# Fourier stage of an eight-layer network: ScalarE's square root moved from the head of one step to the middle of the step before

## The chip, the cores and the metric

The kernel is one program on one core of a Trainium2 chip. The metric is the time of one execution on the device, in microseconds; shown are the median of three runs and the range. The profile is of one execution: its span runs from the first to the last of the program's own instructions.

## The reference

The input x is 16 batches of 256 tokens of 128 features. Eight sub-layers follow one another, each `x = x + f(layernorm(x))`: attention with 16 heads of 64, a gated feed-forward, attention with 16 heads of 8, a gated feed-forward, a Fourier attention, a mixture of four attention experts, rotary attention, and a feed-forward with weights of plus and minus one. The change lies in the Fourier attention alone:

```
def _L2_attn_ref(x, Wq, Wk, Wv):
    ...
    fk = jnp.fft.rfft(k, axis=-1)
    fk = fk / (jnp.abs(fk) + EPS)
    fq = jnp.fft.rfft(q, axis=-1)
    fq = fq / (jnp.abs(fq) + EPS)
    fv = jnp.fft.rfft(v, axis=-1)
    fkv = jnp.cumsum(fk * fv, axis=-2)
    values_hat = jnp.fft.irfft(fkv * jnp.conj(fq), n=D, axis=-1)
    return x + values_hat
```

## The kernel before

The network is a chain of stages, each a block in which every engine has a program of its own, written out by hand; engines wait for each other on semaphores. `fourier_attention` is such a stage. It takes the 16 batches one after the other and is pipelined over steps: `pipeline` calls every engine's `step(s)` for `s.at` from -4 to 16. `s.has(o)` says whether batch `s.at + o` exists, and `s.n(o, per, plus)` is the semaphore count that goes with that batch. So one step works on several batches at different depths. The order within an engine is the order of the code, and an instruction that waits holds up all that stands behind it on its engine.

One batch b passes through these places (lines of the kernel before):

- TensorE L1639 projects the normalised, transposed x onto the spectra of k, q and v in one product per tile of 128 tokens (`psP`, three steps ahead).
- ScalarE L1683 and L1684 take the squares of the spectra of k and q (`square`) and copy all three out of PSUM (`kqv`), two steps ahead. VectorE L1742 adds the squares of real and imaginary part (`power`).
- ScalarE L1674 takes the square root (`size`). This is the instruction that the change moves. It stands at the head of ScalarE's step, for batch b = s.at + 1.
- VectorE L1709 adds EPS, L1711 takes the reciprocal, L1715 scales q and then k to length one in place, L1720 to L1728 multiply k by v as complex numbers (`kv`).
- TensorE L1631 transposes the scaled q (`psQ`); ScalarE L1694 copies it (`qT`). TensorE L1652 and L1653 form the running sum over tokens with a triangular matrix (`psC`); ScalarE L1696 copies it (`total`).
- The product with conj(q) is split: VectorE L1738 and L1747 make the real part (`straight`, `final`), POOL (GpSimd) L1614, L1615 and L1617 make the imaginary part (`across`, `final`).
- TensorE L1662 transforms back (`psX`), VectorE L1733 adds the result to x, and L138 takes the statistics for the next stage.

Every second step the layer norm of two more batches passes through the same engines: VectorE L307 and L312, TensorE L321, ScalarE L327.

Within one step the order is therefore, before the change:

- TensorE: psQ(s+1), psP(s+3), the layer norm's transposes in every second step, psC(s+1), psX(s).
- ScalarE: root(s+1), squares and copies(s+2), the layer norm's copy in every second step, qT(s+1), total(s+1).
- VectorE: EPS, reciprocal, scaling and products(s+1), x(s-1), straight(s), power(s+2), final(s), statistics(s-1), layer norm in every second step.
- POOL: across(s) twice, final(s).

`size` and `power` are single buffers; `kqv`, `kv`, `qT` and `total` are held twice.

Of the kernel before, what the change touches and what calls it, by code (L numbers as in the profile page):

```python
# [12 lines left out]
ACT = mybir.ActivationFunctionType  # L13
# [377 lines left out]
def pipeline(engine, plan, step):  # L391

    for at in range(-LEAD, plan.first):
        step(Step(plan, at, None))
    if plan.rounds:
        with engine.Fori(0, plan.rounds) as turns:
            for u in range(plan.unroll):
                step(Step(plan, plan.first + u, turns))
    for at in range(plan.first + plan.rounds * plan.unroll, plan.jobs + plan.drain):
        step(Step(plan, at, None))  # L400
# [1165 lines left out]
def fourier_attention(nc, m, w):  # L1566
# [5 lines left out]
    with ExitStack() as ctx:  # L1572
# [3 lines left out]
        power = sb("power", [P, 2, 2, FREQS])  # L1576
        size = sb("size", [P, 2, 2, FREQS])
# [11 lines left out]
        projected, kqv_ready, dve_step, power_ready, size_ready = (  # L1589
            sem("projected"), sem("kqv_ready"), sem("dve_step"), sem("power_ready"), sem("size_ready"))  # L1590
# [14 lines left out]
        @block.gpsimd  # L1605
        def _(pool):
            def step(s):
                if s.has(0):
                    c = s.parity(0)
                    wait_alone(pool, total_copied, s.n(0, 1, 1), pool_passed)  # L1610
                    wait_alone(pool, qT_ready, s.n(0, 1, 1), pool_passed)
                    if s.known(0, 1):
                        wait_alone(pool, out_ready, s.n(0), pool_passed)
                    pool.tensor_tensor(across[:, 0, :], total[:, c, 1, :], qT[:, c, 0, :], ALU.mult).then_inc(across_step, 1)  # L1614
                    pool.tensor_tensor(across[:, 1, :], total[:, c, 0, :], qT[:, c, 1, :], ALU.mult).then_inc(across_step, 1)  # L1615
                    wait_alone(pool, across_step, s.n(0, 2, 2), pool_passed)
                    pool.tensor_tensor(final[:, 1, :], across[:, 0, :], across[:, 1, :], ALU.subtract).then_inc(across_ready, 1)  # L1617

            pipeline(pool, plan, step)
# [47 lines left out]
        @block.scalar  # L1667
        def _(act):
            def step(s):
                if s.at == -4:  # L1670
                    norm.root(act)
                if s.has(1):
                    act.wait_ge(power_ready, s.n(1, 1, 1))
                    act.activation(size[:, :, :, :], power[:, :, :, :], ACT.Sqrt).then_inc(size_ready, 1)  # L1674
                if s.has(2):
                    c = s.parity(2)
                    act.wait_ge(projected, s.n(2, 1, 1))
                    if s.known(2, 1):
                        act.wait_ge(power_ready, s.n(2))
                    if s.known(2, 2):  # L1680
                        act.wait_ge(q_turned, s.n(2, 1, -1))
                    for t in range(2):
                        act.activation(square[:, t, :], psP[t][:, 0:2 * F2], ACT.Square)  # L1683
                        k = act.activation(kqv[:, c, t, :], psP[t][:, 0:3 * F2], ACT.Copy)  # L1684
                    k.then_inc(kqv_ready, 1)
                if s.has(4) and s.at % 2 == 0:
                    norm.keep(act, s.at // 2 + 2)
                if s.has(1):
                    c = s.parity(1)
                    act.wait_ge(q_turned, s.n(1, 1, 1))  # L1690
                    if s.known(1, 2):
                        act.wait_ge(final_ready, s.n(1, 1, -1))
                        act.wait_ge(across_ready, s.n(1, 1, -1))
                    act.activation(qT[:, c, :, :].rearrange("f i t -> f (i t)"), psQ[0:FREQS, :], ACT.Copy).then_inc(qT_ready, 1)  # L1694
                    act.wait_ge(total_ready, s.n(1, 1, 1))
                    act.activation(total[:, c, :, :].rearrange("f i t -> f (i t)"), psC[0:FREQS, :], ACT.Copy).then_inc(total_copied, 1)  # L1696

            pipeline(act, plan, step)

        @block.vector  # L1700
# [410 lines left out]
```

## Time and profile before

| | us |
|---|---|
| median of 3 runs | 2358.84 |
| range of the runs | 2354.91 to 2360.76 |
| span of the profiled execution | 2356.1 |
| Fourier stage in it, first and last instruction of VectorE | 899.9 to 1070.6 |

The profiled execution has no time of its own beside its span; the median of the runs is 2.7 us above that span. Over the whole span TensorE is busy 89%, VectorE 77%, ScalarE 62% and POOL 29% of the time. The page cuts the span into 40 slices of 59 us; the Fourier stage fills some three of them (the 16th to the 18th), and the granted clock of TensorE there is 0.7, 0.7 and 0.6 of full speed by the line PEclk, where most other slices have 0.9 or more. In a row of the timeline the numbers are the start in us from the span's start and the duration; in square brackets stands how long the engine had been idle and who released it.

### The profile page before, as it was taken

To read this page: it belongs to the slowest core of one execution; us is meant where nothing else is said; L and a number is where in the kernel's file an instruction comes from. 1 tells how busy PE (TensorE), PEld (TensorE's weight loads), DVE (VectorE), ACT (ScalarE), POOL (GpSimd) and SP (SyncE) were. 2 spreads that over 40 slices of the span, in tenths; PEclk is the share of its full clock that TensorE was granted. 3 is DMA by queue.
4 is the path that set the end of the run, shared out by engine and by line. 5 is a ranking of instruction groups with operands and counts; after the bars stand their busy time and mean duration, and the time that the engine had idled before them with its cause. 6 is when DMAs were issued, how large, how long until landed. Compare 5 with 4: busy or idle time off the path is not lost. (4 is left out here: it accounts for less than half of the span.)

```text
span 2356.1 us, 66550 instructions
## 1 busy us (share of the span) xinstructions
PE 2100.5 (89%) x21573; PEld 1247.3 (53%) x21573; DVE 1806.2 (77%) x4556; ACT 1460.9 (62%) x3730; POOL 693.0 (29%) x1221
## 2 busy tenths in 40 slices
PE   5999999986899896666899999999999988888798
PEld 4777777754455453443445555555555544444355
DVE  7878887745788645775789999999999878776563
ACT  3655565532488723322678888888888877777431
POOL 2111111101344000222343344344433455552110
PEclk9999999998699997776799999999999999999899
DMA  5000000001343000001334434443444333331000
GB/s 162 2 2 2 2 2 2 2 1 36 120 129 123 30 1 1 1 0 53 126 123 127 131 127 128 128 133 126 129 130 131 124 107 105 103 100 56 1 18 19
DMA packets 198397, 167.47 MB, mean 71 GB/s; under 512 B 15445, under 2 KB 178198, under 8 KB 198198
## 3 DMA queue, kind: packets, MB, share of 16 engines
q1 hardware_dynamic: 198198, 164.90, 22.1%
q8 instruction: 114, 1.87, 0.3%
q14 instruction: 85, 0.70, 0.1%
HBM read 85.42 MB, written 77.63 MB: 69 GB/s over the span
## 5 line engine op out<-in xcount | busy, mean ns | idle before, releaser
L831 DVE TENSOR_REDUCE a_rowmax<-a_psS 128x2 f32<-128x512 f32 x1536 | 965.2, 684 | 141.3 <-PE a_psS L596 137.2
L754 ACT ACTIVATE a_probs<-a_psT 128x512 f32<-128x512 f32 x1536 | 830.6, 601 | 228.5 <-PE a_psT L603 228.1
L596 PE MATMUL a_psS<-stackk,stackq 49*128 49x256 bf16 x3072 | 498.8, 279 | 45.2 <-DMA stackq<-a_negmaxT 14.7
L603 PE MATMUL a_psT<-stackq,stackk 51*128 51x256 bf16 x3072 | 482.4, 274 | 2.1 <-ACT a_probs L754 1.9
L645 PE MATMUL a_psO<-a_probs,values 128*32 128x256 f32 x6144 | 413.9, 387 | 1.4 <-ACT a_probs L754 1.4
L596 PEld LDWEIGHTS a_psS<-stackk,stackq 49*128 49x128 bf16 x3072 | 220.8, 95 | 295.2 <-DVE a_rowmax L831 113.8
L645 PEld LDWEIGHTS a_psO<-a_probs,values 128*32 128x32 f32 x6144 | 161.0, 109 | 146.4 <-issue 51.3
L1175 ACT ACTIVATE a_probs<-a_psS,a_negmax 128x256 f32<-128x256 f32 x256 | 121.0, 473 | 183.0 <-DVE a_negmax L1199 183.0
L603 PEld LDWEIGHTS a_psT<-stackq,stackk 51*128 51x128 bf16 x3072 | 217.5, 94 | 19.2 <-ACT a_probs L754 8.1
L1059 POOL TENSOR_TENSOR a_vr<-a_v,a_rsum 128x256 f32<-128x256 f32 x128 | 79.8, 623 | 392.1 <-DVE a_rsum L1260 371.8
L1197 DVE CUSTOM_DVE_ANT_0 a_psS<-a_psS,causal 128x256 f32<-128x256 f32 x256 | 114.8, 448 | 72.1 <-PE a_psS L1081 60.2
L953 POOL COPY a_xcur<-xT 128x256 f32 (+1 forms) x80 | 31.8, 397 | 468.9 <-ACT values L778 372.6
L982 POOL TENSOR_TENSOR a_parts<-a_rest,a_parts 128x512 bf16<-128x512 f32 x96 | 111.2, 1158 | 17.3 <-POOL a_parts L980 17.1
L992 POOL TENSOR_SCALAR a_negmax<-a_rowmax 128x16 bf16<-128x16 f32 x192 | 45.0, 252 | 232.4 <-DVE a_rowmax L831 188.7
L978 POOL TENSOR_TENSOR a_rest<-a_raw,a_parts 128x512 f32<-128x512 f32 x80 | 92.6, 1158 | 14.8 <-POOL a_parts L976 14.8
L1077 PE MATMUL a_psS<-a_qT,a_kT 64*128 64x256 f32 x512 | 90.5, 429 | 5.2 <-DVE a_qT L1208 2.9
L1177 ACT ACTIVATE a_probs<-a_psS,a_negmax 128x128 f32<-128x128 f32 x256 | 93.4, 365 | 0.0
L664 PE MATMUL a_shared<-identity,a_oT 128*128 128x128 f32 x384 | 62.2, 285 | 32.9 <-ACT a_raw L744 29.2
L1412 DVE TENSOR_TENSOR f_hidden<-f_silu,f_up 128x512 f32<-128x512 f32 x48 | 33.0, 687 | 72.9 <-ACT f_silu L1393 72.9
L1393 ACT ACTIVATE f_silu<-f_gate 128x512 f32<-128x512 f32 x48 | 28.7, 597 | 93.9 <-PE f_up L1365 93.9
L1091 PE MATMUL a_psQ<-xT,l_wq 128*64 128x256 f32 x512 | 84.1, 407 | 1.0 <-PEq L154 1.0
L1199 DVE CUSTOM_DVE_ANT_0 a_psS<-a_psS,causal 128x128 f32<-128x128 f32 x256 | 84.8, 331 | 0.0
(305 smaller groups left out, 3907.1 us busy)
## 6 DMA issues: line engine op xcount, KB each, us to landing
a_scratch<-a_parts SPq DMA_DIRECT2D x192, 192.0 KB, 2.4
stackq<-a_scratch SPq DMA_DIRECT2D x192, 192.0 KB
stackk<-a_scratch SPq DMA_DIRECT2D x192, 192.0 KB
a_scratch<-a_parts SPq DMA_DIRECT2D x192, 128.0 KB, 2.3
a_scratch<-a_parts SPq DMA_DIRECT2D x192, 64.0 KB, 1.9
stackq<-a_negmaxT SPq DMA_DIRECT2D x192, 8.0 KB
x<-in_x SPq DMA_DIRECT2D x4, 512.0 KB, 6.2
out<-x SPq DMA_DIRECT2D x8, 256.0 KB, 2.3
```

The source lines that it names most:

```text
L596: return pe.matmul(psS[score_bank(s, u)[0]][:, t * SEQ:(t + 1) * SEQ], stackq[r:r + MAX_ROW, b, pr, t * P:(t + 1) * P], stackk[r:r + MAX_R ...
L603: return pe.matmul(psT[shifted_bank(s, u)[0]][:, t * SEQ:(t + 1) * SEQ], stackk[r:r + ZERO_ROW, b, pr, t * P:(t + 1) * P], stackq[r:r + ZE ...
L645: mm = pe.matmul(psO[SLOT * j:SLOT * (j + 1), half, :], values[:, s.parity(-1), t, VALUE_AT + SLOT * (8 * i + 4 * half + j) - 9 * i:VALUE_ ...
L754: act.activation(probs[:, h, :], psT[shifted_bank(s, u)[0]][:, :], ACT.Exp, scale=of(s, off).exp_scale).then_inc(exp_done, 1)
L831: dve.tensor_reduce(rowmax[:, s.parity(1), u, :], psS[score_bank(s, u)[0]][:, :].rearrange("p (t k) -> p t k", t=2), AX_X, ALU.max).then_i ...
L978: pool.tensor_tensor(rest[:, :, :], whole, parts[:, :, 0, :], ALU.subtract).then_inc(rest_ready, 1)
L982: pool.tensor_tensor(parts[:, :, 2, :], rest[:, :, :], parts[:, :, 1, :], ALU.subtract).then_inc(parts_ready, 1)
L1077: pe.matmul(psS[a][h][:, 0:SEQ], kT[r, a, 0:P], qT[r, a, :], start=True, stop=True, tile_position=(64 * h, 0), skip_group_check=True)
L1175: act.activation(probs[:, a, h, 0:SEQ], psS[a][h][:, 0:SEQ], ACT.Exp, scale=-1.0, bias=negmax[:, a, 2 * h:2 * h + 1], accum_out=sums[:, a, ...
L1177: act.activation(probs[:, a, h, SEQ:384], psS[a][h][:, SEQ:384], ACT.Exp, scale=-1.0, bias=negmax[:, a, 2 * h + 1:2 * h + 2], accum_out=su ...
L1197: dve.tensor_tensor_reduce(out=psS[a][h][:, 0:SEQ], in0=psS[a][h][:, 0:SEQ], in1=m.causal[:, :], scale=-1.0, scalar=-NEG, op0=ALU.add, op1 ...
L1199: dve.tensor_tensor_reduce(out=psS[a][h][:, SEQ:384], in0=psS[a][h][:, SEQ:384], in1=m.causal[:, 0:P], scale=-1.0, scalar=-NEG, op0=ALU.ad ...
```

## The change

ScalarE's square root (L1674) leaves the head of the step, where it served batch s+1, and is issued behind the squares and copies of batch s+2, for that batch s+2. It now stands ahead of the layer norm's copy, of qT(s+1) and of total(s+1). It waits for `power` of batch s+2, which VectorE makes in the same step, and, since `size` is a single buffer, for the second of VectorE's seven counted operations on batch s+1, the reciprocal, which is the last to read it.

```
-                if s.has(1):
-                    act.wait_ge(power_ready, s.n(1, 1, 1))
-                    act.activation(size[:, :, :, :], power[:, :, :, :], ACT.Sqrt).then_inc(size_ready, 1)
                 if s.has(2):
                     c = s.parity(2)
                     act.wait_ge(projected, s.n(2, 1, 1))
...
                     k.then_inc(kqv_ready, 1)
+                if s.has(2):
+                    act.wait_ge(power_ready, s.n(2, 1, 1))
+                    if s.known(2, 1):
+                        act.wait_ge(dve_step, s.n(1, 7, 2))
+                    act.activation(size[:, :, :, :], power[:, :, :, :], ACT.Sqrt).then_inc(size_ready, 1)
                 if s.has(4) and s.at % 2 == 0:
                     norm.keep(act, s.at // 2 + 2)
```

No other engine's order changes. The two new lines shift the numbers of the lines behind them by two.

ScalarE in a step with the layer norm's copy, before, from the `total` that ends the step ahead of it (fft_size is the square root's output, fft_psP0 and fft_psP1 the projections of the two tiles, xT the layer norm's copy):

```order
L1696 ACTIVATE fft_total<-fft_psC 65x512
L1674 ACTIVATE fft_size<-fft_power 128x260
L1683 ACTIVATE fft_square<-fft_psP0 128x260
L1684 ACTIVATE fft_kqv<-fft_psP0 128x390
L1683 ACTIVATE fft_square<-fft_psP1 128x260
L1684 ACTIVATE fft_kqv<-fft_psP1 128x390
L327 ACTIVATE xT<-fft_turned1 128x512
L1694 ACTIVATE fft_qT<-fft_psQ 65x512
L1696 ACTIVATE fft_total<-fft_psC 65x512
```

The square root stands right behind the `total` of the step before. The same stretch in the changed kernel:

```order
L1698 ACTIVATE fft_total<-fft_psC 65x512
L1680 ACTIVATE fft_square<-fft_psP0 128x260
L1681 ACTIVATE fft_kqv<-fft_psP0 128x390
L1680 ACTIVATE fft_square<-fft_psP1 128x260
L1681 ACTIVATE fft_kqv<-fft_psP1 128x390
L1687 ACTIVATE fft_size<-fft_power 128x260
L327 ACTIVATE xT<-fft_turned1 128x512
L1696 ACTIVATE fft_qT<-fft_psQ 65x512
L1698 ACTIVATE fft_total<-fft_psC 65x512
```

Between `total` and the square root now stand the four operations that read the projections, and three that wait for TensorE stand behind it. At the start of the stage the difference is this (ScalarE, from the first squares on):

```order
-L1683 ACTIVATE fft_square<-fft_psP0 128x260
-L1684 ACTIVATE fft_kqv<-fft_psP0 128x390
-L1683 ACTIVATE fft_square<-fft_psP1 128x260
-L1684 ACTIVATE fft_kqv<-fft_psP1 128x390
+L1680 ACTIVATE fft_square<-fft_psP0 128x260
+L1681 ACTIVATE fft_kqv<-fft_psP0 128x390
+L1680 ACTIVATE fft_square<-fft_psP1 128x260
+L1681 ACTIVATE fft_kqv<-fft_psP1 128x390
+L1687 ACTIVATE fft_size<-fft_power 128x260
 L327 ACTIVATE xT<-fft_turned1 128x512
-L1674 ACTIVATE fft_size<-fft_power 128x260
```

The first square root passes ahead of the layer norm's second copy.

## Rows read from the trace of the kernel before

**Rows 1.** Busy time by stretch: stretch, length, PE, PEld, DVE, ACT, POOL, PEclk, DMA, GB/s.
```profile
899.00:1071.00 172.00, 108.98 (x416) 74.39 (x416) 120.66 (x297) 50.60 (x122) 35.51 (x48) 0.71 0.00 0
...
1001.10:1004.20 3.10, 3.10 (x8) 2.06 (x9) 3.03 (x10) 0.00 (x0) 0.00 (x0) 0.50 0.00 0
1051.70:1054.20 2.50, 2.50 (x8) 1.71 (x9) 1.85 (x6) 0.00 (x0) 0.00 (x0) 0.50 0.00 0
1062.70:1064.40 1.70, 1.70 (x9) 1.52 (x8) 0.00 (x0) 0.59 (x1) 0.00 (x0) 0.50 0.00 0
```

**Rows 2.** Waits in the stage: who waited for whom, us in total, times, longest.
```profile
PE fft_psQ L1631 <- DVE fft_kqv L1715: 49.6, 16, 4.5
...
DVE fft_size L1709 <- ACT fft_size L1674: 38.4, 15, 4.4
```

**Rows 3.** Timeline, all engines, a step without layer norm on VectorE: start, us, engine.
```profile
997.28 0.59 ACT L1696 ACTIVATE fft_total<-fft_psC 65x512 f32<-65x512 f32 x1 [3.71 <-PE fft_psC L1653]
997.78 0.41 ACT L1674 ACTIVATE fft_size<-fft_power 128x260 f32<-128x260 f32 x1
...
998.22 0.30 DVE L1709 TENSOR_SCALAR fft_size<-fft_size 128x260 f32<-128x260 f32 x1 [0.49 <-ACT fft_size L1674]
998.32 0.77 POOL L1614 TENSOR_TENSOR fft_across<-fft_total,fft_qT 65x256 f32<-65x256 f32 x1 [6.37 <-PE fft_psX L1662]
...
1000.36 0.94 DVE L1715 TENSOR_TENSOR fft_kqv<-fft_kqv,fft_inverse 128x260 f32<-128x260 f32 x2
...
1001.02 1.12 PE L1631 MATMUL fft_psQ<-identity,fft_kqv 128*65 128x128 f32 x4 [2.88 <-DVE fft_kqv L1715]
...
1001.93 2.81 PE L1639 MATMUL fft_psP<-fa_kqv,xT 128*128 128x390 f32 x4
...
1002.96 0.68 DVE L1738 TENSOR_TENSOR fft_straight<-fft_total,fft_qT 65x512 f32<-65x512 f32 x1
...
1003.56 0.42 DVE L1742 TENSOR_TENSOR fft_power<-fft_square 128x260 f32<-128x260 f32 x1
...
1004.23 0.47 DVE L138 BATCH_NORM_STATS2 stats<-x 128x6 f32<-128x128 f32 x2
...
1005.38 1.06 PE L1652 MATMUL fft_psC<-upto,fft_kv 128*65 128x256 f32 x2
...
1007.54 0.59 ACT L1696 ACTIVATE fft_total<-fft_psC 65x512 f32<-65x512 f32 x1 [0.84 <-PE fft_psC L1653]
```

**Rows 4.** Timeline, VectorE: the step with layer norm ahead of it, and the step behind.
```profile
989.50 0.30 DVE L1709 TENSOR_SCALAR fft_size<-fft_size 128x260 f32<-128x260 f32 x1 [2.31 <-ACT fft_size L1674]
...
997.03 0.69 DVE L312 TENSOR_TENSOR x<-x,fft_xn 128x512 f32<-128x512 f32 x1
...
1008.48 0.30 DVE L1709 TENSOR_SCALAR fft_size<-fft_size 128x260 f32<-128x260 f32 x1 [3.77 <-ACT fft_size L1674]
```

**Rows 5.** Timeline at the stage's end, where POOL and VectorE run together.
```profile
1064.69 0.72 POOL L1614 TENSOR_TENSOR fft_across<-fft_total,fft_qT 65x256 f32<-65x256 f32 x1 [6.80 <-PE fft_psX L1662]
1064.89 1.07 DVE L1738 TENSOR_TENSOR fft_straight<-fft_total,fft_qT 65x512 f32<-65x512 f32 x1
1065.38 1.17 POOL L1615 TENSOR_TENSOR fft_across<-fft_total,fft_qT 65x256 f32<-65x256 f32 x1
```

**Rows 6.** VectorE by line in the stage: duration in ns, least, median, most.
```profile
L1709 DVE TENSOR_SCALAR fft_size<-fft_size x16: 295/297/812, 915.1 to 1055.4; 128x260 f32<-128x260 f32 x16
...
L1711 DVE RECIPROCAL fft_inverse<-fft_size x16: 1777/1778/1780, 915.4 to 1055.7; 128x260 f32<-128x260 f32 x16
...
L1715 DVE TENSOR_TENSOR fft_kqv<-fft_kqv,fft_inverse x32: 414/426/644, 917.2 to 1058.1; 128x260 f32<-128x260 f32 x32
```

**Rows 7.** Timeline, VectorE: the first `power`, the first and the last addition of EPS.
```profile
910.18 0.43 DVE L1742 TENSOR_TENSOR fft_power<-fft_square 128x260 f32<-128x260 f32 x1 [3.85 <-ACT fft_kqv L1684]
...
915.05 0.30 DVE L1709 TENSOR_SCALAR fft_size<-fft_size 128x260 f32<-128x260 f32 x1 [4.45 <-ACT fft_size L1674]
...
1055.40 0.30 DVE L1709 TENSOR_SCALAR fft_size<-fft_size 128x260 f32<-128x260 f32 x1 [1.84 <-ACT fft_size L1674]
```

## The prediction

> **What bounds the kernel now.** I read the busy time by stretch first, then the waits of the Fourier stage, then its timeline step by step. The busy time shows that no engine is full in the stage's 172 us: VectorE works 120.7, TensorE 109.0, ScalarE 50.6, POOL 35.5, and TensorE's granted clock is 0.71 on the mean [rows 1]. So the stage hangs on a circle of waits. Two of them show it: VectorE waits 38.4 us in 15 places for the square root before it can add EPS, and TensorE waits 49.6 us in 16 places for VectorE's scaled q [rows 2].
>
> The timeline shows the circle. `total` starts at 997.28, and the square root only behind it on ScalarE, at 997.78. Its input is there long before: the next one, `power` at 1003.56, is done 3.6 us ahead of the next `total`. VectorE starts on EPS at 998.22, TensorE on psQ at 1001.02, on psP at 1001.93, on psC at 1005.38, and the next `total` starts at 1007.54 [rows 3]. One turn is 10.26 us there, and the turn ahead of it, from EPS at 989.50 to EPS at 998.22, took 8.72 [rows 4]. In that circle VectorE stands idle while TensorE works, and TensorE while VectorE works. From the first EPS at 915.05 to the last at 1055.40 there are 15 turns in 140.35 us, 9.36 each [rows 7].
>
> **The change part by part.** Nothing is added but two waits on ScalarE, and nothing is removed; the 16 square roots of 0.41 us are issued elsewhere. No DMA is moved, and ScalarE has the room: 50.6 of 172 us [rows 1].
>
> *The wait that goes.* The square root of a batch now follows its own `power`. In the step shown, `power` ends at 1003.98 (1003.56 + 0.42). From the square root's start to EPS is 0.44 us (997.78 to 998.22), so EPS could start at 1004.42 [rows 3]. VectorE is busy until its statistics end at 1004.70, so it never waits there; the spare is 0.28 us. All the waits for the square root go but the first. That one was 4.45 us [rows 7], so 38.4 - 4.45 = 33.95 us leave the 15 turns, and 140.35 - 33.95 = 106.4 remain: 7.09 us of VectorE's own work per step. It is made of short steps of 6.48 us (998.22 to 1004.70) and steps with layer norm of 8.22 (989.50 to 997.72) [rows 3, 4].
>
> *The head.* The first `power` ends at 910.61. Now the root follows at once, and EPS 0.44 later, at 911.1 in place of 915.05: 3.95 us [rows 7].
>
> *What is late next.* The other users must keep up with some 7 us. `straight` stands 4.74 us behind EPS and needs `total` of the step before. In the step shown `total` comes 9.32 us after EPS, and has until 6.48 + 4.74 - 0.6 = 10.6 [rows 3]. The copies behind the moved root are held until `power`: root, layer norm copy and qT behind it take some half a microsecond each, so `total` could start from about 1005.5 on, and its input came at 1007.5 [rows 3]: nothing lost. TensorE waits 49.6 / 16 = 3.1 us per step, so its work at the present mix of clocks is 9.36 - 3.1 = 6.3 us per step: it fits. I cost the new order of ScalarE at nothing; if the cover of 2 us were gone, it would be half a microsecond a step.
>
> *What is given back.* POOL's three operations start with `total`, 1.04 us after its start (997.28 to 998.32). Before, that was always 0.1 us after EPS, so two of them lay beside the reciprocal [rows 3]. The reciprocal takes 1777 to 1780 ns whatever POOL does [rows 6]. The operations with two inputs are not so even: where they meet POOL, `straight` takes 1.07 against 0.68 us [rows 3, 5], scaling 644 ns against 426, and the addition of EPS 812 against 297 [rows 6]. That is 0.22 to 0.51 per meeting; I take 0.4, as `straight` has. One meeting per step, in the scaling, is paid already with 0.2. Now POOL's start is set by `total`, not by EPS. After a step with layer norm `total` comes 7.8 us after EPS (997.28 - 989.50) and the next EPS 8.2 after, so POOL starts 0.6 us after EPS and meets one operation behind the reciprocal. After a short step it starts 9.32 + 1.04 - 6.48 = 3.9 us after EPS, amid the products, and meets three. The mean is two meetings: 2 x 0.4 - 0.2 = 0.6 us per step, and a little more in the last steps, which are all short: 0.65. Bounds: nothing, and three times 0.51.
>
> The Trainium skill (SBUF — State Buffer, "Who interferes with whom") says that a VectorE instruction with two SBUF inputs and a GpSimd instruction that reads SBUF exclude each other, whichever issues second being blocked until the first is done. The trace agrees in kind, 1.07 against 0.68 us for `straight`, and in the reciprocal with its one input, which doesn't change. By the full length of POOL's operations the sum would be the third rival's below.
>
> *The sum.* 7.09 + 0.65 = 7.74 us per step, and 15 steps from 911.1 end at 1027.2 in place of 1055.4: 28.2 us. What follows the last EPS, some 15 us, and what lies outside the stage is unchanged. Of the profiled execution's span of 2356.1 us that leaves 2327.9. The median of the runs is 2.7 us above that span, so I subtract from the median: 2358.8 - 28.2 = **2330.6 us**.
>
> **The rivals.**
>
> *Fewer meetings.* If POOL falls beside the reciprocal after all, or TensorE's clock rises and `total` comes early enough, the step is VectorE's bare 7.09: the last EPS at 1017.5, 37.9 us gained, **2320.9**. For it speaks that a `total` one to two microseconds earlier in the short steps would do; against it, that `total` then depends on TensorE in every step.
>
> *TensorE becomes the bound.* The granted clock was 0.50, that is 1.2 GHz, through the three short stretches, and TensorE was busy in all of each [rows 1]. At that level psQ takes 0.91 (1001.02 to 1001.93) [rows 3], psP with the layer norm's transposes 3.45 (to 1005.38), psC 2.5 and psX 1.7 [rows 1]: 8.56, and 7.65 without the transposes, which are as many as psQ's. Six of 15 steps have them: 8.0 per step, and with small gaps 8.3. If the clock stayed at 1.2 GHz the last EPS would come at 1035.6, a gain of 19.8: **2339.0**. For it speaks the stage's mean of 0.71; against it, that the page's slices outside the stage, where TensorE is mostly nine tenths busy, have a granted clock of 0.9 or more.
>
> *No change.* POOL's three operations of 0.72 to 0.77 us could each hold VectorE for their whole length, 2.2 us per step: 9.3 per step, the last EPS at 1050.6, 4.8 gained, **2354.0**. The row of `straight` speaks against it, with 0.39 lost of 0.72. That the wait merely moves, to `straight` or to x, so that the change does not do what it says, comes out alike: the head's 4 us. Against it stand the spares above.
>
> *Slower.* The lock can work both ways: `across` took 1.17 against 0.72 us beside `straight` [rows 5], and psX, and with it x on VectorE and `power` and the moved root behind x, wait for POOL's last operation. With three meetings each way at 0.51, a step is 7.09 + 3.06 = 10.15, the last EPS comes at 1063.4, 8 us later: **2366.8**. It decides from 9.62 us per step on, (1055.4 - 911.1) / 15. Against it speaks that POOL has but 2.2 us of work in a step, and that no row shows three meetings in one.
>
> **How the numbers follow.** A change below 0.3%, 7 us, can't be told from none here: the three runs lie 5.9 us apart. Chances: the forecast 0.62, fewer meetings 0.14, TensorE as the bound 0.12; these are faster, 0.88. Whole-length meetings or a wait that only moves 0.08, the same. Slower 0.04. The range runs from 2322, nearly the bare VectorE, to 2344, TensorE at 1.2 GHz (2339) with another 5 us of meetings. It leaves out the 0.12 of the last two cases and the ends of the others.
>
> **What would show it.** In the profile after, the wait of EPS for the square root should fall from 38.4 us to about 2, the first EPS start some 4 us sooner after the first `power`, EPS follow EPS every 7.7 us, VectorE be the fullest engine of the stage, and the two-input operations of VectorE and `across` lie above their medians of before in the short steps. TensorE's wait for the scaled q should shrink to under 2 us per step. I am wrong if VectorE waits as long elsewhere, at `straight`, `power` or x; if the step is 8 us or more with TensorE never idle; or if the operations beside POOL grow by over 1 us per step.

## The result and the profile after

| | before | after |
|---|---|---|
| median | 2358.14 us, 4 runs | 2330.80 us, 4 runs |
| range of the runs | 2354.91 to 2360.76 | 2330.36 to 2331.32 |
| span of the profiled execution | 2356.1 | 2329.6 |
| Fourier stage, first statistics of its layer norm to those of the next stage | 899.86 to 1070.98: 171.1 | 895.54 to 1039.05: 143.5 |
| first `power` to first EPS | 4.87 | 0.92 |
| EPS after EPS, mean of 15 | 9.36 | 7.70 |

The ratio is 0.9877, with a 95% interval of 0.9862 to 0.9892: 27.3 us less. The stage itself gave 27.6 us. The profiled execution after has also a time of its own, 2331.32 us, 1.7 us above its span.

The stage as a row of the busy time by stretch (columns as in [rows 1]; kernel after):

```profile
895.54:1039.05 143.51, 95.47 (x416) 65.45 (x416) 129.58 (x294) 50.60 (x122) 39.26 (x48) 0.79 0.00 1
```

VectorE is busy for 129.6 of 143.5 us, 90%; between the same two marks it was busy for 120.1 of 171.1 before, 70% ([rows 1] has 120.7 for a slightly wider stretch). It does the same 294 operations in 9.5 us more. POOL's three operations have grown too, from 35.5 to 39.3 us. TensorE's granted clock is 0.79 in place of 0.71, and its busy time 95.5 in place of 109.0. (Of the slices of the page before, the 16th to 18th have 0.7 each; the 0.6 belongs to the 19th, which the stage reaches with its last 11 us.)

The waits (kernel after; columns as in [rows 2]):

```profile
ACT fft_size L1687 <- DVE fft_power L1744: 57.8, 16, 5.8
PE fft_psQ L1631 <- DVE fft_kqv L1717: 25.9, 11, 4.0
DVE fft_size L1711 <- ACT fft_size L1687: 0.6, 2, 0.5
```

VectorE's 38.4 us of waiting for the square root have become 0.6. Now ScalarE waits for VectorE instead, 57.8 us in 16 places, which costs nothing by itself since ScalarE works 50.6 us in the stage. TensorE's wait for the scaled q has halved.

The timeline of one step and the start of the next (kernel after; VectorE, POOL and the square root):

```profile
984.44 0.28 DVE L1711 TENSOR_SCALAR fft_size<-fft_size 128x260 f32<-128x260 f32 x1
...
988.18 0.72 POOL L1614 TENSOR_TENSOR fft_across<-fft_total,fft_qT 65x256 f32<-65x256 f32 x1 [8.20 <-PE fft_psX L1662]
988.24 0.81 DVE L1729 TENSOR_TENSOR fft_kv<-fft_prod 128x130 f32<-128x130 f32 x1
...
988.97 0.81 DVE L1730 TENSOR_TENSOR fft_kv<-fft_cross 128x130 f32<-128x130 f32 x1
...
989.81 0.72 POOL L1617 TENSOR_TENSOR fft_final<-fft_across 65x256 f32<-65x256 f32 x1 [0.18 <-POOL fft_across L1615]
990.04 1.04 DVE L1740 TENSOR_TENSOR fft_straight<-fft_total,fft_qT 65x512 f32<-65x512 f32 x1
...
991.00 0.41 DVE L1744 TENSOR_TENSOR fft_power<-fft_square 128x260 f32<-128x260 f32 x1
...
991.45 0.42 ACT L1687 ACTIVATE fft_size<-fft_power 128x260 f32<-128x260 f32 x1 [2.41 <-DVE fft_power L1744]
...
993.20 1.27 POOL L1614 TENSOR_TENSOR fft_across<-fft_total,fft_qT 65x256 f32<-65x256 f32 x1 [2.67 <-PE fft_psX L1662]
...
993.81 0.82 DVE L1711 TENSOR_SCALAR fft_size<-fft_size 128x260 f32<-128x260 f32 x1
```

The square root starts right at the end of `power` (991.00 + 0.41 to 991.45) and is done by 991.87, two microseconds before VectorE wants it at 993.81. In between VectorE never stops. What makes this step 9.37 us long is the layer norm in it and the meetings with POOL: both `kv` operations take 0.81 us, and `straight` 1.04 against 0.68 [rows 3]. The EPS that opens the next step takes 0.82 against 0.28. By line (kernel after, columns as in [rows 6]) a `kv` operation has 0.29 us as its median and 0.81 as its most:

```profile
L1729 DVE TENSOR_TENSOR fft_kv<-fft_prod x16: 294/295/810, 910.6 to 1027.5; 128x130 f32<-128x130 f32 x16
```

The first steps answer to [rows 7] (timeline, VectorE, kernel after; the first `power`, the first and the last EPS):

```profile
905.85 0.43 DVE L1744 TENSOR_TENSOR fft_power<-fft_square 128x260 f32<-128x260 f32 x1 [3.86 <-ACT fft_kqv L1681]
906.77 0.30 DVE L1711 TENSOR_SCALAR fft_size<-fft_size 128x260 f32<-128x260 f32 x1 [0.48 <-ACT fft_size L1687]
...
1022.22 0.27 DVE L1711 TENSOR_SCALAR fft_size<-fft_size 128x260 f32<-128x260 f32 x1
```

What the meetings cost can be added up from the timelines: for each VectorE operation that overlaps one of POOL's in the stage, its time above the median of the same operation where none overlaps. Over the 15 steps this is 4.0 us before, 0.27 per step, in 15 operations that grew by more than 0.1 us, and 13.0 us after, 0.87 per step, in 29. What VectorE does without these additions and without waits is 6.62 to 6.68 us per step in these two and in every run below that leaves VectorE's operations as they are.

Stages that the change does not touch are not equal in the two profiles. The attention stage with 16 heads of 8 ran from 562.65 to 822.08 before and from 562.64 to 817.02 after, 5.1 us less; the mixture and rotary stage from 1070.98 to 2189.17 and from 1039.05 to 2163.58, 6.3 us more. The two nearly cancel. In the runs below these two lie between 254 and 262 and between 1115 and 1125 us, in no order that goes with an edit. So an edit in the Fourier stage is judged below by the length of that stage in the profile, and the time of the run stands beside it. There is one profile for each kernel, and those of the experiments are from three chips; how far the stage itself varies from one execution to the next was not measured.

### The profile page after: what moved, and what is told of

It reads as the page before. It is cut to its first block and busy times, and to the rows that moved or that the text cites. A ratio compares the mean times of both kernels' runs of the same rounds, so it can differ in the third digit from the quotient of the medians.

```text
span 2329.6 us, 66565 instructions
## 1 busy us (share of the span) xinstructions
PE 2085.3 (90%) x21573; PEld 1237.6 (53%) x21573; DVE 1814.9 (78%) x4556; ACT 1460.6 (63%) x3730; POOL 695.9 (30%) x1221
```

## The experiments

The theory: the circle root, VectorE, TensorE, `total`, root is cut, VectorE sets the pace with 7.09 us of work of its own, and its meetings with POOL add 0.6. The rivals: TensorE gained by its higher clock and sets the pace; the meetings are not what lengthens VectorE's operations; it matters only that the root is ahead of `total`, or that it is ahead of all three copies.

### Where the square root must stand

The square root between qT and `total`, behind the layer norm's copy:

```
                 if s.has(4) and s.at % 2 == 0:
                     norm.keep(act, s.at // 2 + 2)
...
                     act.activation(qT[:, c, :, :].rearrange("f i t -> f (i t)"), psQ[0:FREQS, :], ACT.Copy).then_inc(qT_ready, 1)
+                if s.has(2):
+                    act.wait_ge(power_ready, s.n(2, 1, 1))
+                    if s.known(2, 1):
+                        act.wait_ge(dve_step, s.n(1, 7, 2))
+                    act.activation(size[:, :, :, :], power[:, :, :, :], ACT.Sqrt).then_inc(size_ready, 1)
...
                     act.activation(total[:, c, :, :].rearrange("f i t -> f (i t)"), psC[0:FREQS, :], ACT.Copy).then_inc(total_copied, 1)
```

> The square root of batch s+2 stands behind qT(s+1) and the layer norm's copy, and still ahead of total(s+1). Theory: what held VectorE up was the wait for total, which ends the circle; qT's input is ready some 3 us after EPS, long before power, so the root still comes right behind power except in steps with layer norm, where the copy of the transposes may be a little late. Stage within 4 us of the changed kernel's 143.5 us, EPS after EPS 7.7 to 7.9 us, about 2330 to 2336 us in all. Rival: it matters that the root is ahead of every copy that waits for TensorE; then most of the waits for the square root come back, 20 us or more of the 34, stage above 155 us, 2345 or more.

The stage took 156.4 us, the run 2343.7: 12.9 us, about half of the gain, are gone, and the theory as I had it, that only `total` matters, fell. The stage is as long as the rival said, but of the waits for the square root 13.7 us came back, not 20 or more. The timeline of a step with a layer norm copy (this run) shows why:

```profile
977.75 0.42 DVE L1746 TENSOR_TENSOR fft_power<-fft_square 128x260 f32<-128x260 f32 x1
...
978.72 1.06 PE L321 MATMUL fft_turned<-identity,fft_xn 128*128 128x128 f32 x4
...
979.82 0.60 ACT L327 ACTIVATE xT<-fft_turned 128x512 f32<-128x512 f32 x1 [8.42 <-PE fft_turned L321]
980.31 0.58 ACT L1691 ACTIVATE fft_qT<-fft_psQ 65x512 f32<-65x512 f32 x1
980.79 0.41 ACT L1696 ACTIVATE fft_size<-fft_power 128x260 f32<-128x260 f32 x1
981.24 0.29 DVE L1713 TENSOR_SCALAR fft_size<-fft_size 128x260 f32<-128x260 f32 x1 [2.33 <-ACT fft_size L1696]
```

`power` is done at 978.17, but TensorE's transposes end at 979.78, behind psP, and the copy of them, qT and only then the root follow: EPS waits 2.33 us. In the steps without that copy EPS waits once, for 0.15 us, so there qT is early enough. The first EPS too waits 4.45 us again, as before the change, so the 4 us at the head are among those lost. To tell the two copies apart, the order squares, qT, root, layer norm's copy, `total`:

```
                     k.then_inc(kqv_ready, 1)
+                if s.has(1):
+                    c = s.parity(1)
+                    act.wait_ge(q_turned, s.n(1, 1, 1))
...
+                    act.activation(qT[:, c, :, :].rearrange("f i t -> f (i t)"), psQ[0:FREQS, :], ACT.Copy).then_inc(qT_ready, 1)
                 if s.has(2):
                     act.wait_ge(power_ready, s.n(2, 1, 1))
```

> Order of ScalarE's step: squares and copies, qT(s+1), square root(s+2), the layer norm's copy, total(s+1). It differs from the run root_behind_qT by the layer norm's copy alone, which is behind the root again. Theory after that run: qT's input is early and costs nothing, the layer norm's copy (its transposes stand behind psP on TensorE) held the root up in every second step; so EPS after EPS 7.6 to 7.8 us, the stage 142 to 145 us as in the changed kernel, first EPS about 1 us after the first power. Rival: qT holds the root as well; then the stage lies between, 147 us or more.

The stage took 147.0 us (2326.5 us in all), on the rival's line of 147. But the waits of this run say that qT does not hold the root: EPS waits for it 0.6 us in the whole stage, as after the change. EPS follows EPS every 7.95 us, where 7.6 to 7.8 had been expected.

```profile
ACT fft_size L1694 <- DVE fft_power L1746: 29.5, 15, 2.9
DVE fft_size L1713 <- ACT fft_size L1694: 0.6, 2, 0.5
```

What grew is VectorE's busy time, 133.4 us against 129.6 (busy time by stretch), while the stage is 3.5 us longer. The growth lies beside POOL: in the 15 steps the meetings cost 16.9 us against 13.0, in 35 operations against 29. So qT is free as far as the wait goes, but with the earlier qT POOL's operations fall at other places and meet more of VectorE's. The layer norm's copy is what must not stand ahead of the root: the two runs differ by it alone, and by 9.4 us of the stage.

### What the meetings with POOL cost

POOL with one operation in place of three, once in the changed kernel and once in the kernel before:

```
-                    pool.tensor_tensor(across[:, 0, :], total[:, c, 1, :], qT[:, c, 0, :], ALU.mult).then_inc(across_step, 1)
-                    pool.tensor_tensor(across[:, 1, :], total[:, c, 0, :], qT[:, c, 1, :], ALU.mult).then_inc(across_step, 1)
-                    wait_alone(pool, across_step, s.n(0, 2, 2), pool_passed)
-                    pool.tensor_tensor(final[:, 1, :], across[:, 0, :], across[:, 1, :], ALU.subtract).then_inc(across_ready, 1)
+                    pool.tensor_tensor(final[:, 1, :], total[:, c, 1, :], qT[:, c, 0, :], ALU.mult).then_inc(across_ready, 1)
```

> Changed kernel, but POOL makes the imaginary half of final with one product in place of two products and a difference (two thirds of POOL's work in the stage are left out). Theory: VectorE bounds the stage, and its meetings with POOL's three operations cost it about 0.6 us a step; with one operation they fall to a third, so EPS follows EPS every 7.2 to 7.4 us in place of 7.70, the stage is 5 to 8 us shorter (136 to 139 us) and VectorE's busy time in it falls from 129.6 to about 122 to 124. Rival: the operations on VectorE grew for another reason, or TensorE sets the pace; then the stage stays within 2 us of 143.5.

> Kernel before the change with the same single POOL operation. Theory: there POOL starts beside the reciprocal and meets VectorE once a step, in the scaling of q, for 0.2 us, so at most 3 to 4 us come off the 171.1 us of the stage, half of what the changed kernel gains from it. Rival: POOL's meetings cost the same in both orders; then it gains as much as the changed kernel, 5 to 8 us.

The stage of each as a row of the busy time by stretch. The changed kernel with one operation:

```profile
897.64:1029.58 131.94, 90.75 (x416) 63.66 (x416) 118.65 (x293) 50.69 (x122) 12.87 (x16) 0.80 0.00 1
```

The kernel before with one operation:

```profile
899.10:1061.90 162.80, 103.13 (x416) 70.31 (x416) 117.35 (x294) 50.66 (x122) 12.12 (x16) 0.75 0.00 1
```

In the changed kernel the stage is 131.9 us, 11.6 shorter and more than I had expected. VectorE loses 10.9 us of busy time, and EPS follows EPS every 7.09 us: the figure that the prediction had for VectorE's own work. So two of POOL's three operations cost 7.70 - 7.09 = 0.61 us per step. The one that is left still meets 9 of VectorE's operations in the 15 steps and costs 4.05 us, 0.27 per step, as much as all meetings in the kernel before. Of the 11.6 us, 9.0 lie in the 15 steps; the rest is nearly all at the end of the stage, from the last reciprocal on, 14.0 us in place of 16.5: there the last psX waits for POOL's last operation (3.0 us in the kernel after), and nothing else is left to do.

In the kernel before 8.3 us went, twice what I had expected and the rival's size, but not for the rival's reason. Here VectorE's busy time fell by 2.7 us only, most of it the meeting in the scaling. Its wait for the square root, where the rest of the circle ends, fell from 38.4 to 33.5 us, and TensorE's busy time from 109.0 to 103.1 us, as its granted clock went from 0.71 to 0.75. What raised the clock is not shown: TensorE's wait ahead of psQ was hardly shorter, 47.9 us against 49.6.

### Whether TensorE sets the pace

The product back without the imaginary half:

```
-                        for i in range(2):
-                            mm = pe.matmul(psX[:, t * D:(t + 1) * D], final[:, i, t * P:(t + 1) * P], w.back[:, i, :], start=(i == 0), stop=(i == 1))
+                        mm = pe.matmul(psX[:, t * D:(t + 1) * D], final[:, 0, t * P:(t + 1) * P], w.back[:, 0, :], start=True, stop=True)
```

> Changed kernel with half of the product back (psX): the imaginary half of the inverse transform is left out, four of eight TensorE instructions a batch, 7 to 14 us of TensorE's 95.5 busy us in the stage by its clock. Theory: VectorE sets the pace, TensorE has gaps: stage within 3 us of 143.5, EPS after EPS 7.6 to 7.9. Rival: the gain came from a fuller TensorE with a higher clock (0.79 against 0.71) and TensorE now sets the pace: the stage is 7 us or more shorter.

The stage of this run, busy time by stretch:

```profile
897.40:1039.66 142.26, 90.63 (x352) 59.59 (x352) 130.04 (x294) 50.71 (x122) 39.52 (x48) 0.76 0.00 1
```

64 of TensorE's 416 instructions are gone, but only 4.8 us of its busy time, as the granted clock was 0.76 in place of 0.79; the stage is 142.3 us, 1.2 us shorter. EPS after EPS is 7.73, against 7.70. The whole run was 2323.3 us, but the difference lies in other stages (the mixture stage was 1116.3 us long in this profile). TensorE does not set the pace after the change; the rival falls.

### Taking VectorE's work and the meetings away

Two edits that keep the result of the stage. The first lets the square root add EPS itself, as a bias of 1e-16 under the root, which differs from the root plus 1e-8 by at most 1e-8, and drops VectorE's addition (of the diff only what tells; the counts of the counted operations go from seven to six):

```
-                    act.activation(size[:, :, :, :], power[:, :, :, :], ACT.Sqrt).then_inc(size_ready, 1)
+                    act.activation(size[:, :, :, :], power[:, :, :, :], ACT.Sqrt, bias=eps2[:, 0:1]).then_inc(size_ready, 1)
...
+                    dve.memset(eps2[:, :], 1e-16).then_inc(eps_ready, 1)
...
-                    dve.tensor_scalar(size[:, :, :, :], size[:, :, :, :], 1e-8, None, ALU.add).then_inc(dve_step, 1)
-                    dve.wait_ge(dve_step, s.n(1, 7, 1))
```

> Changed kernel without VectorE's addition of EPS: the square root takes 1e-16 as its bias, so size is already the root of power + 1e-16, and VectorE starts with the reciprocal. Theory: VectorE sets the pace, so its 0.33 us a step and the meetings of that operation with POOL (0.8 in place of 0.3 us in some steps) come off in full: reciprocal after reciprocal 7.2 to 7.4 us in place of 7.70, the stage 5 to 8 us shorter than 143.5, about 2323 to 2326 us. Rival: TensorE or ScalarE sets the pace; stage within 2 us of 143.5.

> The same edit in the kernel before the change. Theory: there the operation stands in the circle root, EPS, reciprocal, scaling, TensorE, total, so its 0.33 us a step come off too, 5 us of the 171.1 us of the stage, and a few us more or less by how TensorE's clock falls, as with the single POOL operation: 161 to 167 us. If VectorE had slack there, nothing would come off.

The second starts POOL beside the reciprocal of a later batch:

```
                     wait_alone(pool, qT_ready, s.n(0, 1, 1), pool_passed)
+                    if s.has(2):
+                        wait_alone(pool, dve_step, s.n(2, 7, 1), pool_passed)
```

> Changed kernel, but POOL's three operations on batch s wait until VectorE has added EPS for batch s+2, so that they lie beside the reciprocal and not amid the products. Theory: the meetings cost 0.6 us a step and this takes most of them away: EPS after EPS 7.1 to 7.3 us in place of 7.70, stage 6 to 9 us shorter than 143.5, about 2322 to 2325 us, VectorE's busy time in the stage near 121. Rival: psX(s) now waits for POOL into the next step and holds up psQ behind it on TensorE by a us or more; if TensorE has no room for that, EPS after EPS is 7.7 or more and nothing is gained.

And both, POOL then waiting for VectorE's last operation ahead of the reciprocal:

```
+                    if s.has(5) and s.at % 2 == 1:
+                        wait_alone(pool, norm.x_added, (s.at + 5) // 2 + 1, pool_passed)
+                    elif s.has(-1):
+                        wait_alone(pool, stats_done, s.n(-1, 1, 1), pool_passed)
```

> Both edits, EPS in the root and POOL beside the reciprocal; with the addition gone, POOL waits for VectorE's last operation ahead of the reciprocal (statistics, or the layer norm's addition to x). Theory: both gains add, reciprocal after reciprocal 6.75 to 6.95 us, stage 128 to 133 us, 2315 to 2321 us. Rival: TensorE, with 95 us of work in the stage and psX late, becomes the bound near 7.2 us; then no better than the better one of the two.

| | us (range) | ratio to before | stage | per step | VectorE busy |
|---|---|---|---|---|---|
| before | 2355.28 (2348.50 to 2362.42, 7 runs) | | 171.1 | 9.36 | 120.1 |
| before, EPS in the root | 2344.68, one run | | 166.8 | 9.07 | 116.9 |
| after | 2330.80 | 0.9877 (0.9862 to 0.9892) | 143.5 | 7.70 | 129.6 |
| after, EPS in the root | 2325.13 (2322.15 to 2329.14) | 0.9872 (0.9837 to 0.9907) | 139.5 | 7.44 | 125.7 |
| after, POOL beside the reciprocal | 2322.20 (2318.78 to 2330.35) | 0.9867 (0.9828 to 0.9906) | 137.9 | 7.36 | 123.5 |
| after, both | 2319.99 (2316.78 to 2323.39) | 0.9842 (0.9808 to 0.9876) | 136.9 | 7.17 | 118.4 |

The stages, steps and busy times are of one profile each, those of before and after from the first two profiles; the times of before and of the three lower kernels were measured together, on one chip.

EPS in the root took 4.3 us off the stage of the kernel before, inside what was expected. In the changed kernel each edit shortened the stage, by 4.0 and 5.6 us, both a little less than expected (5 to 8 and 6 to 9); the two together by 6.6, to 136.9 where 128 to 133 had been expected, and to 7.17 us a step where 6.75 to 6.95 had been. That is near the rival's 7.2, but TensorE did not set the pace: VectorE is busy for 103.2 of the 107.5 us of the 15 steps. The step missed its range because meetings remain, 0.52 us of it, nearly all in the scaling. At the end of the stage, from the last reciprocal on, this kernel is 1.6 us longer than the changed one, 18.1 against 16.5: POOL's last operation on a batch now falls into a later step, and psX stands behind it. The waits of that run, and one such place in its timeline:

```profile
PE fft_psX L1668 <- issue: 25.4, 11, 4.8
...
DVE x L1741 <- PE fft_psX L1668: 9.9, 5, 4.8
```

```profile
952.88 0.87 POOL L1623 TENSOR_TENSOR fft_final<-fft_across 65x256 f32<-65x256 f32 x1 [0.18 <-POOL fft_across L1621]
...
953.85 1.54 PE L1668 MATMUL fft_psX<-fa_back,fft_final 65*128 65x128 f32 x8 [2.94 <-issue]
```

VectorE waits 9.9 us for psX, 8.6 of them behind the last reciprocal, where it waited 5.2 after the change. The 25.4 us ahead of psX are put down to "issue", which names no releaser, but the timeline names POOL: psX starts 0.10 us after the end of POOL's last operation on the batch in 13 of the 16 batches. In the changed kernel it does so in one. The second edit alone shows what is left of the meetings (timeline of that run, POOL and VectorE):

```profile
961.39 1.78 DVE L1715 RECIPROCAL fft_inverse<-fft_size 128x260 f32<-128x260 f32 x1
961.63 0.72 POOL L1616 TENSOR_TENSOR fft_across<-fft_total,fft_qT 65x256 f32<-65x256 f32 x1 [5.92 <-DVE fft_size L1713]
962.32 0.72 POOL L1617 TENSOR_TENSOR fft_across<-fft_total,fft_qT 65x256 f32<-65x256 f32 x1
963.20 1.29 DVE L1719 TENSOR_TENSOR fft_kqv<-fft_kqv,fft_inverse 128x260 f32<-128x260 f32 x2
963.21 1.00 POOL L1619 TENSOR_TENSOR fft_final<-fft_across 65x256 f32<-65x256 f32 x1 [0.18 <-POOL fft_across L1617]
```

Two of POOL's operations lie free beside the reciprocal; the third starts 10 ns behind the scaling of q, is held beside it (1.00 us in place of 0.72) and then holds the scaling of k, so that the two take 1.29 us together in place of 0.77. That is the 0.52 us by which this run's short steps, 6.74, stand above the 6.22 of the run with one POOL operation.

The kernel with both edits has the lowest median and the shortest stage of those that compute the whole; from the one with POOL beside the reciprocal alone it can't be told apart (137.9 us, and overlapping ranges). That its time is below that of the change alone rests on the stage's 136.9 against 143.5 us; the ratios were taken on different occasions and their intervals overlap.

## Why the prediction was right

*The wait that goes.* Right. EPS waits 0.6 us in place of 38.4, and the root starts as `power` ends. What was left of a step was put at 7.09 us and called VectorE's own work; the run with one POOL operation has exactly that. That the two agree to 0.01 us is in part luck: both hold 0.27 us of meetings, before in 15 operations and with one POOL operation in 9. Without any meeting a step would be some 6.8 us, an estimate from 7.09 less 0.27.

*The head.* Right: 4.87 us from the first `power` to the first EPS became 0.92, 3.95 us.

*What is late next.* Right in its result, nothing: x makes VectorE wait 5.2 us as before, `power` 4.5 in place of 3.9, `straight` never. The cover for "the new order of ScalarE costs nothing" was put too simply. The layer norm's copy, of the three copies behind the root, is the one that matters: ahead of the root it costs 9.4 us of the stage (156.4 against 147.0, with qT ahead in both), and the two together 12.9 (against 143.5). The prediction spoke of `total` alone as what had held the root; of the 27.6 us, a third hang on the layer norm's copy.

*What is given back.* Right in size: the meetings grew by 0.60 us a step, from 0.27 to 0.87, against 0.65 forecast, and the run with one POOL operation takes 0.61 away. So is the count, 29 operations in 15 steps against two a step. The places were not all as forecast. That POOL started 0.1 us after EPS "always" before is so for 12 of the 16 batches; in two it started ahead of EPS, and the 0.81 us of EPS in [rows 6] are from these. After a short step POOL does meet three operations, in the step shown the two `kv` and `straight`, from 3.7 us behind EPS. After a step with layer norm it starts 0.6 us ahead of EPS, not behind it, and holds up EPS itself. And an operation that met POOL grew by 0.45 us on the mean and 0.55 at most, where 0.4 was taken. EPS was counted among the operations with two inputs; it has one, and grows all the same.

*The sum.* 28.2 us predicted, 27.3 measured in the medians and 27.6 in the stage. The head gave 4.0 as forecast and the 15 steps 24.9 for 24.3; the end of the stage, put down as unchanged, is 1.3 us longer (16.5 against 15.3 from the last reciprocal on), since there too POOL meets more of VectorE. That the other stages came out alike is in part chance: their differences of 5 and 6 us had opposite signs.

The rivals: fewer meetings is what the run with one POOL operation shows, 7.09; TensorE as the bound fell with the half product; meetings of 2.2 us a step did not come. But the prediction's argument against them, that `straight` lost 0.39 us and not 0.72, doesn't hold: in [rows 5] POOL's product had begun 0.20 us ahead of `straight`, ended at 1065.41, and `straight` ended 0.55 us behind that, its own 0.68 less 0.13. So `straight` was held until POOL's operation ended. It is the same with each of the 52 VectorE operations of the two profiles that grew by more than 0.1 us: counted from the end of a POOL operation, it takes its undisturbed time less 0.12 to 0.14 us. A step loses less than 2.2 us because POOL has often begun already, is itself held, or runs beside an operation that it doesn't hold.

## What to carry to other kernels

On an engine that takes its instructions in order, put one that is ready ahead of those that wait for a third engine, and check every copy that it passes, not only the one that ends the circle: here the copy in every second step was worth 9.4 of the 27.6 us. When a circle of waits is cut, the fullest engine becomes the bound, and work that used to run beside its waits now runs beside its work: price the operations of the two engines that hold each other before you count the gain. What moves in one stage by a few microseconds is read from that stage's length, since the others wander by as much.

## What the runs showed of the hardware

A VectorE operation with two inputs in SBUF that grew beside a POOL operation had been held until that one ended, whatever its own length, and so lost what was left of it less some 0.13 us: up to 0.55 us in the kernel after. A `kv` product of 130 elements went from 0.295 to 0.810 us. The addition of EPS, with one input, went from 0.28 to 0.82 as well. The reciprocal, with one input too, stayed at 1.777 to 1.780 us, and `x`, with one of its inputs in PSUM, at 0.42; the scaling by the layer norm (L307), an operation of the same kind as EPS, grew by 0.05 at most. What sets EPS apart from these no run here shows. It goes both ways: POOL's first product took up to 1.27 us and its second up to 1.52, in place of 0.72. That second one, in the kernel after, waited while `straight` came to its end and `power` ran its own 0.41 us.

TensorE's mean granted clock in the stage changed with the order of the other engines' work: 0.71 of full speed before, 0.79 after and 0.83 with POOL beside the reciprocal, with the same 416 instructions, whose busy time went from 109.0 to 95.5 and 90.6 us. It did not go by the length of the step alone: it was 0.80 with one POOL operation, whose steps of 7.09 us are the shortest, and 0.72 in the kernel before with EPS in the root, whose steps are 0.29 us shorter than before. What sets it no run here shows.
